# A linear-attention and FP4 feed-forward block: the float32r rests formed on TensorE and copied by ScalarE, and the orders around the seam

## The edit

For tiles 0, 1 and 2 of h and pair 1 of x, the turning is no longer a transpose but a product with the identity that leaves the PSUM group open; once ScalarE has copied the high part, TensorE adds the negative identity times that copy to the same bank, and ScalarE copies the rest out, where VectorE subtracted. The orders of all four engines in feed-forward slots 0 to 4 are redone, a reciprocal root of the last pair moves a slot later, five extra products fill a wait ahead of the first scores, and the turning of an x pair goes between the two halves of a down product.

```diff
-X_NORM_IN = {12: 0, 14: 1, 17: 2, 18: 3}
+X_NORM_IN = {12: 0, 14: 1, 16: 2, 19: 3}
-X_ROUND_IN = {14: 0, 17: 1, 19: 2, 21: 3}
+X_ROUND_IN = {14: 0, 17: 1, 18: 2, 21: 3}
+FILL_SCORES = 5
+REST_ON_TENSOR, X_REST_ON_TENSOR = (0, 1, 2), (1,)
+        minus_ident = sb("minus_ident", [P, P], F32R)
-        Y_BANK = {T: 5 if T == OWN - 2 else 4 for T in range(OWN)}
+        Y_BANK = {T: 5 if T in (OWN - 3, OWN - 1) else 4 for T in range(OWN)}
...
 GpSimd, slots of the feed-forward part
-                if 0 <= T - 1 < OWN:
+                if T == 1:
+                    x_gain(2)
+                    h_scale(0, lambda: x_shift(2))
+                elif 0 <= T - 1 < OWN:
                     h_scale(T - 1)
-                if s in X_SHIFT_IN:
+                if T == 3:
+                    second_rstd(TILES - 1)
+                if 0 <= T < OWN:
+                    h_divide(T)
+                if s in X_SHIFT_IN and T != 1:
+                    x_gain(X_SHIFT_IN[s])
                     x_shift(X_SHIFT_IN[s])
...
 ScalarE
+            def x_rest(k):
+                act.wait_ge(F["xTr"], 1)
+                nc.scalar.activation(xqTL[:, k % 2].rearrange("p c t n -> p (c t n)"), xT_of(k), ACT.Copy).then_inc(F["xTL"], 1)
+
+            def h_rest(T):
+                p = T % 2
+                act.wait_ge(F["hTLb"], T + 1)
+                nc.scalar.activation(hqTL[:, p, FA:FC, :].rearrange("p c n -> p (c n)"), hTb_ps[T], ACT.Copy).then_inc(F["hqTLb"], 1)
+                act.wait_ge(F["hTLa"], T + 1)
+                nc.scalar.activation(hqTL[:, p, 0:FA, :].rearrange("p c n -> p (c n)"), hTa_ps[T], ACT.Copy).then_inc(F["hqTLa"], 1)
...
+                elif T == 0:
                     gate_activated(0)
-                    merged_transposed(s - 2)
...
+                    merged_transposed(TILES - 2)
+                    x_abs(1)
+                    numerators_copied(TILES - 1)
+                    x_norm(2)
+                elif T == 1:
+                    h_abs(0)
+                    gate_activated(1)
+                    x_high(1)
+                    x_rest(1)
+                    merged_transposed(TILES - 1)
+                elif T == 2:
+                    gate_activated(2)
+                    h_abs(1)
+                    x_abs(2)
+                elif T < OWN:
                     h_high(T - 3)
+                    if T > 3:
+                        h_abs(T - 1)
+                    if s in X_ABS_IN:
+                        x_abs(X_ABS_IN[s])
+                    gate_activated(T)
+                    if T - 3 in REST_ON_TENSOR:
+                        h_rest(T - 3)
+                    if s in X_TRANSPOSE_IN:
+                        x_high(X_TRANSPOSE_IN[s])
+                    if T == 3:
+                        h_abs(2)
+                        x_norm(3)
...
 TensorE
+            def turned(out, tile, added_to, first):
+
+                if not added_to:
+                    return nc.tensor.transpose(out, tile, ident[:])
+                return nc.tensor.matmul(out, tile, ident[:], start=first, stop=False, skip_group_check=True)
+
+            def x_rest(k):
+                pe.wait_ge(F["xTH"], k + 1)
+                pe.wait_ge(W["minus_ready"], 1)
+                nc.tensor.matmul(xT_of(k), minus_ident[:], xqTH[:, k % 2].rearrange("p c t n -> p (c t n)"), start=False, stop=True,
+                                 skip_group_check=True).then_inc(F["xTr"], 1)
+
+            def hidden_rest(T):
+                pe.wait_ge(W["minus_ready"], 1)
+                for lo, hi, b, ready, done in ((FA, FC, hTb_ps[T], "hqTHb", "hTLb"), (0, FA, hTa_ps[T], "hqTHa", "hTLa")):
+                    pe.wait_ge(F[ready], T + 1)
+                    nc.tensor.matmul(b, minus_ident[:], hqTH[:, T % 2, lo:hi, :].rearrange("p c n -> p (c n)"), start=False,
+                                     stop=True, skip_group_check=True).then_inc(F[done], 1)
...
+                        if u == 0 and bank == 0:
+                            keep_warm(FILL_SCORES, 0)
...
                     gate_up(1, (2,))
+                    x_rest(1)
                 elif T == 1:
                     merged_by_channel(TILES - 1)
+                elif T == 2:
+                    gate_up(2, (0,))
                     output_product(TILES - 1)
+                    gate_up(2, (1, 2))
+                    hidden_transposes(0)
...
-                    if T < OWN:
-                        gate_up(T, (0, 1, 2))
+                    gate_up(T, (0, 1))
+                    if T - 3 in REST_ON_TENSOR:
+                        hidden_rest(T - 3)
+                    gate_up(T, (2,))
                     if T + FFN_SLOT in X_TRANSPOSE_IN:
-                        x_transposes(X_TRANSPOSE_IN[T + FFN_SLOT])
-                    if 0 <= T - 3:
+                        down(T - 3, lambda: x_transposes(X_TRANSPOSE_IN[T + FFN_SLOT]))
+                    else:
                         down(T - 3)
-                    if T - 2 < OWN:
-                        hidden_transposes(T - 2)
+                    hidden_transposes(T - 2)
...
 VectorE
                 normalised(TILES - 1)
-                x_low(1)
                 h_round(0, 1)
                 h_product(1, 0)
-                row_statistics(TILES - 2)
                 h_scales(1, 0)
                 attention_added(TILES - 1)
-                row_statistics(TILES - 1)
+                x_maxima(2)
+                x_scales(2)
+                x_reciprocals(2)
+                row_statistics(TILES - 2)
...
+                if T == 2:
+                    h_round(1, 0)
+                    x_round_sum(2)
+                    x_round(2)
+                    h_product(2, 0)
+                    h_scales(2, 0)
+                    row_statistics(TILES - 1)
+                    return
...
-                low = 0 <= T - 3 < OWN
+                low = T - 3 >= 0 and T - 3 not in REST_ON_TENSOR
```

More of the change, by code:

```diff
@@ L259, in adaln_block @@
             wo_ready absmax_ready scale_ready nsc_ready rcp_ready v_ready a_ready s_ready q_ready wq_ready
-            weights_full weightsH_ready guL_ready wdL_ready wd_padded""".split()
+            weights_full weightsH_ready guL_ready wdL_ready wd_padded minus_ready""".split()
         W = {n: sem("w_" + n) for n in names}
@@ L267, in adaln_block @@
         S = {n: sem("att_" + n) for n in names}
-        names = """xn xc h2 xmax xsc xnsc xr xv xa xs xqn xq xT xTH xTL gate gu sg h hmax hsc hnsc hr hv ha hs hqn hq hTa hTb
+        names = """xn xc h2 xmax xsc xnsc xr xv xa xs xqn xq xT xTH xTL gate gu sg h hmax hsc hnsc hr hv ha hs hqn hq hTa hTb hTLa hTLb xTr
             hqTHa hqTHb hqTLa hqTLb y out pad""".split()
@@ L447, in attention, with second_rstd, x_gain, x_shift @@
                                             pattern=[[0, HPC], [1, P]], channel_multiplier=-1).then_inc(S["maskB_ready"], 1)
[L448 to L453, removed]
+                if is_own(s - 3) and (s - 3) % 2 and s - 3 < TILES - 1:
+                    second_rstd(s - 3)
+            def second_rstd(t):
+                n, two = (t - PAST) // 2 + 1, slice(t - 1 - PAST, t + 1 - PAST)
+                pool.wait_ge(S["var1_ready"], n)
+                nc.gpsimd.tensor_tensor(rstd1[:, two], var_eps1[:], mhalf[:, 0:2], ALU.pow).then_inc(S["rstd1_ready"], 1)
+            def x_gain(k):
                 pool.wait_ge(F["xn"], 2 * k + 2)
                 after(pool, F["xv"], k - 1)
+                nc.gpsimd.tensor_tensor(h2[:, k % 2, :].rearrange("p (t d) -> p t d", t=2), f_xn[:].rearrange("p (t d) -> p t d", t=2),
+                                        cb_row[:].unsqueeze(1).broadcast_to([P, 2, D]), ALU.mult).then_inc(F["xc"], 1)
+            def x_shift(k):
                 two = h2[:, k % 2, :].rearrange("p (t d) -> p t d", t=2)
-                nc.gpsimd.tensor_tensor(two, f_xn[:].rearrange("p (t d) -> p t d", t=2),
-                                        cb_row[:].unsqueeze(1).broadcast_to([P, 2, D]), ALU.mult).then_inc(F["xc"], 1)
                 pool.wait_ge(F["xc"], k + 1)
@@ L474, in x_scale, with h_scale @@
                                         ALU.mult).then_inc(F["xq"], 1)
-            def h_scale(T):
+            def h_scale(T, between=None):
                 p, t = T % 2, T % 4
@@ L488, in h_scale @@
                                             ALU.mult).then_inc(F["hq"], 1)
+                    if n == 0 and between is not None:
+                        between()
             def h_divide(T):
@@ L510, in feed_forward @@
                     x_scale(X_ROUND_IN[s])
-                if 0 <= T < OWN:
-                    h_divide(T)
             constants()
@@ L768, in feed_forward @@
                 T = s - FFN_SLOT
-                if T == 0:
-                    gate_activated(0)
-                    merged_transposed(s - 2)
[L772 to L776, removed]
-                    h_high(T - 3)
-                if T == OWN + 1:
-                    h_high(OWN - 1)
-                if 0 <= T - 1 < OWN:
```

(85 more changed lines are left out.)

## The computation

```python
h = layernorm(x) * (1 + ca) + sa
x = x + ga * attention(h)                    # causal linear attention, 16 heads, D = 256
h = layernorm(x) * (1 + cb) + sb
x = x + gb * ffn(h)

def fp4_quant_dequant(x):                    # blocks of 16
    scale = maximum(max(abs(xb)) / 6, 1e-12)
    return GRID[searchsorted(MID, abs(xb / scale))] * sign(xb) * scale
def fp4_linear(x, w):
    return einsum('bsk,nk->bsn', fp4_quant_dequant(x), fp4_quant_dequant(w))
def ffn(x):                                  # 256 -> 704 -> 256
    return fp4_linear(silu(fp4_linear(x, w_gate)) * fp4_linear(x, w_up), w_down)
```

## Baseline

| what | value |
|---|---|
| median of 3 runs | 194.41 us (193.03 to 195.28) |
| the profiled execution's own time | 192.49 us |
| its span, slowest core | 190.8 us (cores 188.4 to 190.8) |
| PE busy | 168.6 us (88%) |
| DVE busy | 141.3 us (74%) |
| ACT busy | 100.9 us (53%) |
| POOL busy | 110.8 us (58%) |
| chain that ended last | PE 34%, DVE 31%, issue 12%, ACT 12%, POOL 8% |

### Its profile

The page is one execution under the profiler, slowest core; times in us unless marked ns, Lnnn a source line. Parts: engine busy times, 40 slices in busy tenths (PEclk is TensorE's granted clock), DMA queues, the critical chain, the costliest instruction groups (busy, mean ns, idle before and its releaser), DMA issues.

```text
span 190.8 us, 3433 instructions; the slowest of 8 cores (188.4 to 190.8 us)
## 1 busy us (share of the span) xinstructions
PE 168.6 (88%) x1197; PEld 130.4 (68%) x1197; DVE 141.3 (74%) x327; ACT 100.9 (53%) x197; POOL 110.8 (58%) x140
## 2 busy tenths in 40 slices
PE   2999889999969998999998989988755999999894
PEld 2973454644657864587886878867545997898894
DVE  2469898872797691674974988689989689976983
ACT  3116979879966765372736481760244245335330
POOL 5298464599257848015168669476767766543630
PEclk9999999999996999999999999999995699999999
DMA  4999970000000000000000000000000000000012
GB/s 100 243 276 342 299 235 11 2 0 2 0 3 0 0 3 0 0 3 0 2 5 0 3 0 3 0 0 0 0 0 2 27 3 27 27 5 27 0 47 66
DMA packets 6677, 8.43 MB, mean 44 GB/s; under 512 B 514, under 2 KB 5506, under 8 KB 6660
## 3 DMA queue, kind: packets, MB, share of 16 engines
q1 hardware_dynamic: 6512, 8.19, 14.3%
q10 hardware_dynamic: 148, 0.01, 0.1%
HBM read 7.16 MB, written 1.05 MB: 43 GB/s over the span
## 4 chain that ended last, share of the span: by engine, by line
PE 34%; DVE 31%; issue 12%; ACT 12%; POOL 8%; DMA 2%; ACTq 0%; DVEq 0%; POOLq 0%
PE banks L1143 7%; PE banks L930 4%; PE banks L1092 4%; PE banks L957 3%; DVE f_h L1464 3%; DVE f_hmax L1471 3%; PE banks L1025 3%; ACT ex L654 2%; DMA brow<-kv_bias 2%; PE banks L1005 2%; DVE f_xa L1434 2%; DVE f_hsc L1476 2%; ACT ex L659 2%; POOL f_xq L473 2%; POOL rstd L390 2%
## 5 line engine op out<-in xcount | busy, mean ns | idle before, releaser
L1092 PE MATMUL banks<-guH,f_xqTH 128*128 128x512 f32 (+1 forms) x48 | 19.1, 397 | 1.3 <-DVE f_ha L1457 1.3
L446 POOL TENSOR_SCALAR_AFFINE_SELECT sT<-sT 128x1024 f32<-128x1024 f32 x8 | 8.8, 1098 | 17.9 <-ACT sT L746 17.8
L494 POOL TENSOR_TENSOR f_hv<-f_h,f_hr 128x704 f32<-128x704 f32 (+2 forms) x10 | 12.5, 1246 | 10.8 <-DVE f_hr L1479 10.8
L1092 PE MATMUL banks<-guH,f_xqTL 128*128 128x512 f32 (+1 forms) x48 | 18.0, 375 | 0.0
L1092 PE MATMUL banks<-guL,f_xqTH 128*128 128x512 f32 (+1 forms) x48 | 17.9, 373 | 0.0
L486 POOL TENSOR_TENSOR f_ha<-f_ha,f_hnsc 128x704 f32<-128x704 f32 (+2 forms) x10 | 11.5, 1152 | 9.6 <-DVE f_ha L1457 9.3
L899 PE MATMUL banks<-wqkv,hT 128*128 128x512 f32 x32 | 15.6, 609 | 1.2 <-ACT banks L636 0.9
L930 PE MATMUL banks<-hT,wqkv 128*128 128x512 f32 x32 | 15.1, 605 | 1.0 <-DVE phiT L1313 0.9
L1313 DVE SCALAR_TENSOR_TENSOR phiT<-banks,bqk,ex 128x512 f32<-128x512 f32 x8 | 6.0, 750 | 11.6 <-ACT ex L659 11.6
L717 ACT ACTIVATE banks<-f_hv 128x704 f32<-128x704 f32 (+2 forms) x10 | 6.4, 645 | 14.9 <-POOL f_hv L494 14.9
L1143 PE MATMUL banks<-wdH,hqTH 128*128 128x256 f32 x48 | 13.6, 308 | 0.7 <-DVE X L1447 0.7
(11 more groups left out here) (172 smaller groups left out, 498.3 us busy)
## 6 DMA issues: line engine op xcount, KB each, us to landing
phiT<-x_first SPq DMA_DIRECT2D x2, 512.0 KB, 8.4
X<-x_own SPq DMA_DIRECT2D x2, 512.0 KB, 11.3
wmod_sb<-wmod SPq DMA_DIRECT2D x1, 1024.0 KB, 13.2
out<-X SPq DMA_DIRECT2D x8, 128.0 KB, 1.7
raw_d<-w_down SPq DMA_DIRECT2D x1, 704.0 KB, 11.9
raw_gu<-w_gate SPq DMA_DIRECT2D x1, 640.0 KB, 11.5
raw_gu<-w_up SPq DMA_DIRECT2D x1, 640.0 KB, 11.0
wmod_sb<-wmod SPq DMA_DIRECT2D x1, 512.0 KB, 7.8
```

The costliest lines, as they stand in the source:

```text
L446: nc.gpsimd.affine_select(out=b, in_=b, compare_op=ALU.is_ge, fill=0.0, base=0, pattern=[[0, HPC], [1, P]], channel_multiplier=-1).then_in ...
L494: nc.gpsimd.tensor_tensor(blocks(hv[:, T % 2, lo:hi]), blocks(h[:, T % 2, lo:hi]), per_block(hr[:, T % 4, lo // BLK:hi // BLK], (hi - lo) ...
L1092: last = nc.tensor.matmul(banks[:, base + piece, 0:w], x[:, T // 2 % 2, kc, p, :], g[:, kc, lo:lo + w], start=(n == 0), stop=(n == len(pro ...
```

## Forecast, written ahead of the run

TensorE was taken to starve at the seam, then run at half clock, and past 150 us to be the bound itself. About 7.5 us won less 3.3 paid gave about 4, taken as 3: 191.4 us, between 188.0 and 195.0.

## On the chip

The kernel now needs 3.2% more time.

The changed kernel is slower. Its median of 4 runs is 200.22 us (199.85 to 217.93), against 193.72 us for the kernel before (192.77 to 195.28): the ratio is 1.032, 95% interval 1.022 to 1.042.

What follows compares the result with a forecast made beforehand.

Steps and rivals of the forecast that it cites:

- What bounds the seam: From 137 to 144 us TensorE starves, busy 2.72 of 7 us; its longest wait, 4.1 us, is for scaled x pair 2.
- I count 4.1 us of wait gone: At the seam, starting pair 2 a slot earlier and running the first down product before its turning removes 4.1 us.
- 1 us set aside for a new wait: In the redone slots a new wait may arise, so about 4 us of gain is taken as 3.
- At full clock the 4.92 busy us: Behind the seam's idle stretch, 4.92 busy us of TensorE at half clock shrink by about 2.5 at full clock.
- The price on TensorE: Turnings by product cost 4.0 us more, negative-identity products about 1.3; of these 5.3 us, 3.3 are paid.
- The strongest way to the other side: Longer TensorE-ScalarE handshake in three slots, seam starved, 5.3 us paid, 3 won: 196.7 us; slower by over 1% had chance 0.12.

## Review

### Why the prediction was wrong

Some words first: x goes through the engines in pairs of tiles, the hidden h tile by tile; a slot is one step of the kernel, for one tile of 128 tokens; turning a tile is transposing it into PSUM; the rest is what a float32r copy leaves of it; the seam is where attention ends and the feed-forward part begins.

The changed kernel was forecast at 191.4 us, 3 us below the 194.41 us of the kernel before at that time, and it takes 200.2 us, slower by 3.2%. **The main cause is the order of the other engines' work in feed-forward slots 3 and 4.** TensorE runs ahead and then stands still for 7.2 us until VectorE adds the first down product, and for 2.0 us more until ScalarE copies the rest of the next tile, with a low clock behind the first stop. With the orders of VectorE, ScalarE and GpSimd mended and every extra product of TensorE kept, the kernel takes 190.65 us, 9.6 us less than the change and 1.4% less than the kernel before, which measured 193.29 us beside it.

- **What bounds the seam: right.** The 4.1 us wait for pair 2 did go, and TensorE, which was busy 2.72 of the 7 us from 137 us on, became busy in all 7. It began to turn tile 1 at 144.0 us, where the kernel before did so at 149.8 us: it was 5.8 us ahead.
- **"I count 4.1 us of wait gone", with 1 us set aside for a new wait: the step that failed.** The 4.1 us went, and two waits of 7.2 and 2.0 us came. A wait that goes is a gain only if what comes next on that engine can start. The next piece, the second part of turning tile 1, needs the PSUM bank of the first down product to be emptied. Running that down product early made it ready at 144.1 us, but VectorE's place for the addition had not moved: behind a rounding, a norm shift, a product, a subtraction and a reduction, it came at 151.7 us. In the kernel before the same addition started at 150.05 us, 0.04 us after its product. The prediction followed TensorE's order, and never asked where the addition stood in VectorE's.
- **What I did not read at all: the last pair's layer norm, moved one slot later.** Its norm shift cost VectorE 2.25 us of waiting, since GpSimd ran the reciprocal root behind a scaling. It also let the chain of x pair 3 start late: the absolute value of pair 3 came at 159.2 us in place of 154.3, the gate of tile 4 and the rest of tile 1 stood behind it on ScalarE, and that was the 2.0 us wait. With only this norm put back the kernel took 196.55 us, 3.7 less.
- **"At full clock the 4.92 busy us" behind the old wait "shrink by about 2.5": missed.** The new stop brought a new fall. From 153.1 to 155.8 us the matmuls of 512 columns start 0.43 us apart where they start 0.23 apart later; the granted clock of the 8 us from 152 on is 0.75.
- **The price on TensorE: right in kind, too high in size.** I took 5.3 us for the turnings by product and the products with the negative identity. Turning a tile by product is 1.34 us of the chain of waits for 0.68 by transposes, the negative-identity products are 0.35 a tile, and pair 1 costs 1.13 and 0.25 for 0.63. That makes 3 times 1.01 and 0.75, or 3.8 us. It is not what made the kernel slower: the kernel of 190.65 us has all of it. With all rests given back to VectorE and the changed orders kept, the kernel took 203.5 us, 3.3 more, and TensorE waited 4.8 us for a subtraction of VectorE.
- **The strongest way to the other side** was said to be a longer handshake of TensorE and ScalarE in three slots, with the seam still starved, at 196.7 us. Of that there is the 2.0 us wait for ScalarE's copy, in one slot, and it is the smaller part; the seam was not starved. The larger one is an addition on VectorE, whose place in VectorE's order the change leaves as it was.

The loss can be added up from the two traces. Up to the turning of pair 1 they differ by 0.4 us. Gate and up of tile 4 start 2.2 us later than before, those of tile 5 6.3 us, those of tile 6 8.0 us, and the end is 7.9 us later (the medians are 6.5 apart). The 4.0 us of slot 4 are 2.0 of wait, some 1.3 of low clock (six matmuls 0.2 us longer), 0.35 of negative-identity products, and 0.66 of dearer turning less a wait of 0.4 that the kernel before had there. The 1.7 us of slot 5 are a wait for the addition that grew from 0.3 to 1.5 us, since the turning of pair 3 stands within the down product, and again 0.35.

No partial repair took the stops away, and most of them moved one further on, which is why single runs mislead here. With the addition and the rest of pair 2 put first on VectorE, gate and up of tile 4 started 7.5 us earlier and the kernel was 1.5 us slower (201.7 us). With that and the norm put back it took 197.3 us, with a 5.6 us stop for ScalarE's copy. With that copy put first as well it took 198.5 us, with a 4.2 us stop for the next addition and a clock of 0.76 behind it on the slowest core. Only with the additions of tiles 0 and 1, the copies of the rest, the norm of the last pair and the shift of pair 3 all in their places did it fall to 190.65 us. That is near the 191.4 us that was forecast, but in orders that the change does not have. The last step made two moves at once, an addition on VectorE and the shift of pair 3 on GpSimd; 4.8 of its 7.9 us are won ahead of gate and up of tile 5, where the stop for that addition stood, and how much the shift gave stays open. No run gives the rests back to VectorE in the mended orders, so whether they are worth their 3.8 us on TensorE stays open too. So does whether the five filling products ahead of the first scores give anything: the traces before and after are 0.4 us apart at the seam with them, and no run left them out.

### What to carry to other kernels

When work on the busiest engine is moved earlier, write down for every result it makes early which instruction of which engine takes it up, and what stands ahead of that in that engine's order; if that place does not move, the gain can turn into a wait one step later, as a lead of 5.8 us here turned into a wait of 7.2. The Trainium skill says on its page "Trainium Architecture — The Big Picture", section "Inside one NeuronCore", that each engine has its own instruction stream and that they meet only through semaphores; the trace agrees, and shows the cost: 7 us in which TensorE was busy for 0.04 us and no other engine for more than 4.40. Where several pieces of one chain are misplaced, the time of a partial repair says little: here such repairs moved it by 1.5 us up to 3.7 us down, and all together took off 9.6. So judge each run by where TensorE stops, and by how far it had come before it.

### What the runs showed of the hardware

- **A stop costs twice.** Of seven kernels with a stop of 4 us or more on TensorE in slots 2 to 4, each shows on its slowest core a granted clock of 0.50 to 0.81 over a stretch behind it, of 6 to 15 us; the one with no stop above 1.7 us there kept 1.00 from 116 to 175 us. Such figures are averages over both levels of the clock; at the low level a matmul of 512 columns starts 0.43 us after the last one, at the high level 0.23. The Trainium skill, "TensorE: Matmul & The Clock Gate", section "What's actually happening", has two levels, 1.2 and 2.4 GHz, of which the lower is the default and activity releases the higher; the two distances, 1.87 apart, come near that factor of two, and so does the 0.50 of the kernel before from 144 to 150 us.
- **Equal waits, unequal clocks.** In the kernel with ScalarE's copy first and the second addition still late, cores 0 and 1 show the same waits of TensorE to 0.1 us (4.2 and 2.5). Core 1 ran the stretch from 160 to 175 us at 0.76 and took 197.7 us, core 0 at 1.00 and took 191.3. At the start of gate and up of tile 4, ahead of the stop, core 1 was already 3.6 us later, so 2.8 of the 6.4 us come behind it. With eight cores the slowest sets the time, so a stop that lowers the clock further on only some of them is still paid.
- **A float32 product is two records of a transpose's length.** Turning six blocks leaves 12 records and takes 1.34 us of the chain, 0.11 a record; as transposes it is 6 records and 0.68 us, also 0.11. The Trainium skill, "FP8 and Floating Point Precision", section "TensorE Precision Notes", has true FP32 at 4 passes; an estimate from that page's 4 passes, for 128 columns at the 2.4 GHz named above, is 4 times 53 ns, or 0.21 us, and the trace has 0.22.
